# Half of two adds moved from VectorE to GpSimd in a graph-network kernel, with gathers, scatters and transposes reordered

## The chip, the cores and the metric

The kernel runs on one core of a Trainium2 chip. The metric is the device time of that core, in microseconds (us). TensorE is the matrix engine, VectorE and ScalarE work elementwise, GpSimd works elementwise and issues the indirect DMAs, SyncE issues the plain loads. Each engine runs its own list of instructions in order and meets the others only through semaphores.

## The reference

`x` holds 50000 nodes of 160 features (64 scalars and 32 vectors of 3), and there are 50000 edges. The features of one end of each edge are gathered, multiplied with the 32 edge features by four weight tensors, mapped by `Wm`, and added up per node at the edge's other end. A dense update and a layer norm over the nodes follow.

```python
row, col = (edge_index[0], edge_index[1])              # src, dst
s1 = jnp.einsum('ea,eb,abc->ec', xs, es, W1) * c1
s2 = jnp.einsum('eai,ebi,abc->ec', xv, ev, W2) * c2
out_s = (s1 + s2) * inv_sqrt2
v1 = jnp.einsum('ea,ebi,abc->eci', xs, ev, W3) * c3
v2 = jnp.einsum('eai,eb,abc->eci', xv, es, W4) * c4
out_v = (v1 + v2) * inv_sqrt2
messages = concat([out_s, out_v]) @ Wm + bm
agg = jax.ops.segment_sum(messages, row, num_segments=N_NODES)
ref = x + (concat([x, agg]) @ Wu + bu)
out = layernorm(x + ref)
```

Here `xs, xv` are the two parts of `x[col]`, `es, ev` those of the edge features, and `c1` to `c4` are constants. In `s2` a product is summed over the three components `i` of a vector: that sum is what the two adds of this case compute.

## The kernel before, in words

**Edge stage.** The edges go in 98 groups of 512, four tiles (`TILES`) of 128 edges each. Every engine runs the same series of slots (`run_slots`), and in slot s each works on groups at a fixed distance from s. No instruction is moved at run time: the order on an engine is the order in its `slot` function.

- GpSimd, slot s: four indirect gathers of group s+2 into `xg` (`gather`, line 304), and four indirect scatters of group s-3 that add rows of `summed` into the DRAM table `agg` (`scatter`, line 321). They come in the order two gathers, two scatters, two gathers, two scatters. Since an accumulating DMA reads and writes its row, a pair of scatters waits until all earlier scatters have landed (semaphore `scattered`, line 316). The first pair of a group also waits for `summed_copied` and `idx_step`, and the first gather for `t_ready` and `x_spread`, which say that `xg`'s older contents have been read.
- TensorE, slot s: `transpose_xv(s,1)` and `(s,2)`, `round_w1` and `round_w4` of group s-1, `messages` of s-2, `times_w3(s)`, `round_w4(s-1,1)`, `transpose_xs(s+1)` (line 623), `round_w2(s-1)` (line 648, waits for `parts_added`), `transpose_xv(s+1,0)` (line 631), `sum_same(s-2)` (lines 699 to 702), `round_y(s-1)` (lines 643 and 648).
- VectorE, slot s: `times_xs` (line 494), two tiny operations on row indices of group s-3 (`rows`, lines 534 and 543), `times_xv` 0 and 1 (line 506), `add_parts(s,0)` (line 524), `times_xv` 2, `add_parts(s,1)`, `times_y` (line 514). The multiplies read one operand from PSUM and one, `e_sb`, from SBUF. `add_parts` reads both from SBUF: it adds tiles 10 and 11 of `prod`, and in its second step tiles 14 and 15, to tiles 6 and 7 (128x1024 elements).
- ScalarE, slot s: copies from PSUM, the comparison of source rows (`find_apart`, `find_same`), and `spread_x(s+1)` (line 363) behind the gathers of that group.
- SyncE loads 2.5 MB of edge features for each group into `e_sb`, and the indices.

**Ahead of and behind it.** The table `agg` is filled at the start by 50 DMAs, and the first scatter waits for it. After the last scatter the node stage runs over 98 groups of nodes; the change does not touch it.

## Time and profile before

| what | value |
|---|---|
| median of 3 runs | 1972.01 us (1968.4 to 1972.53) |
| the profiled execution | 1972.53 us, its span 1970.9 us |
| VectorE busy | 1706.0 us (87%) |
| TensorE busy | 1594.3 us (81%) |
| GpSimd busy | 1141.2 us (58%) |
| ScalarE busy | 909.0 us (46%) |
| first scatter starts, last gather starts | 162.0 us, 1633.9 us |

The span is the time from the first to the last instruction in the trace, and 1.6 us of the device time lie outside it. The shares of busy time are means over three stages: filling (to about 160 us), the edge stage proper (to about 1700 us), and the node stage. Only the middle one is touched. On GpSimd, issuing an indirect DMA counts as busy; waiting for its data to land does not.

### The profile page before, as it was taken

The numbers are of one execution on the slowest core, as the hardware profiler recorded it, in microseconds if no ns is written. First come the engines' busy times: TensorE is split into PE (matmuls) and PEld (weight loads), VectorE is DVE, ScalarE is ACT, GpSimd is POOL, SyncE is SP. The second block draws the span as 40 slices with busy tenths as digits, with TensorE's granted clock in tenths as the row PEclk, the third lists the DMA queues.
The fourth block names the chain that finished last, engine by engine and source line by source line (L and its number), as shares of the span: only waits on it lengthen the run. The fifth ranks groups of instructions, "written<-read, shape, count | busy, mean of one in ns | idle before, by whom it ended". The sixth has DMA issues, their size and how long they took to land.

```text
span 1970.9 us, 36557 instructions
## 1 busy us (share of the span) xinstructions
PE 1594.3 (81%) x11180; PEld 941.7 (48%) x11180; DVE 1706.0 (87%) x1976; ACT 909.0 (46%) x1770; POOL 1141.2 (58%) x886
## 2 busy tenths in 40 slices
PE   2635888888888888888888888888888888499995
PEld 1312444444444444444444444444444444488884
DVE  3663999999899999999999999999999996299996
ACT  1302444444434444444445444444444444277775
POOL 3104777777666777777767666776777675322221
PEclk9866999999999999999999989999999999799997
DMA  8997777778777888777777877777787874599996
GB/s 245 374 372 236 236 233 231 226 224 238 218 225 224 236 235 236 236 233 227 226 224 231 239 225 224 234 236 233 231 233 227 233 237 109 149 400 391 390 386 218
DMA packets 192107, 490.82 MB, mean 249 GB/s; under 512 B 51924, under 2 KB 104212, under 8 KB 166994
## 3 DMA queue, kind: packets, MB, share of 16 engines
q1 hardware_dynamic: 108994, 381.38, 53.7%
q0 software_dynamic: 83088, 109.13, 26.3%
q8 instruction: 13, 0.21, 0.0%
q14 instruction: 12, 0.10, 0.0%
HBM read 393.52 MB, written 96.88 MB: 249 GB/s over the span
## 4 chain that ended last, share of the span: by engine, by line
DMA 43%; issue 22%; POOL 18%; DVE 6%; PE 3%; ACT 3%; SPq 3%; POOLq 1%; DVEq 1%; ACTq 0%
DMA agg<-summed,row_idx 32%; POOL agg L321 13%; DMA xg<-in_x_rows,dst_sb 6%; DMA agg<-start_rows 5%; POOL xg L304 5%; DVE stats L592 2%; ACT prod L450 2%; SPq L259 1%; DVE mv L598 1%; DVE rstd L585 1%; PE ps L623 1%; PE ps L648 1%; ACT spread L363 1%; DVE prod L574 1%; PE ps L631 0%
## 5 line engine op out<-in xcount | busy, mean ns | idle before, releaser
L321 POOL DMA_INDIRECT agg<-summed,row_idx x392 | 651.8, 1663 | 430.4 <-DMA agg<-summed,row_idx 279.6
L506 DVE TENSOR_TENSOR prod<-ps,e_sb 128x2048 f32<-128x2048 f32 x294 | 663.5, 2285 | 39.1 <-PE ps L648 30.4
L648 PE MATMUL ps<-prod,w_sb 128*32 128x512 f32 x2352 | 594.9, 620 | 1.0 <-DVE prod L514 0.8
L304 POOL DMA_INDIRECT xg<-in_x_rows,dst_sb x392 | 435.9, 1112 | 186.8 <-issue 121.5
L363 ACT ACTIVATE spread<-xg 128x1536 f32<-128x1536 f32 x98 | 145.6, 1486 | 593.1 <-DMA xg<-in_x_rows,dst_sb 578.6
L514 DVE TENSOR_TENSOR prod<-ps,e_sb 128x3072 f32<-128x3072 f32 x98 | 328.3, 3350 | 0.0
L494 DVE TENSOR_TENSOR prod<-ps,e_sb 128x2048 f32<-128x2048 f32 x98 | 224.1, 2286 | 71.0 <-ACT A_sb L369 47.6
L524 DVE TENSOR_TENSOR prod<-prod 128x1024 f32<-128x1024 f32 x196 | 240.7, 1228 | 15.3
L631 PEld LDWEIGHTS ps<-ident_sb,spread 128*128 128x128 f32 x1176 | 131.2, 146 | 181.6 <-issue 121.6
L744 PE MATMUL ps<-wux_a,prod 128*128 128x160 f32 x784 | 180.6, 312 | 36.2 <-DVE prod L574 32.4
L643 PE MATMUL ps<-prod,w_sb 128*32 128x512 f32 x1176 | 208.5, 606 | 0.0
L450 ACT ACTIVATE prod<-prod,shift_n,rstd 128x160 f32<-128x160 f32 x392 | 171.9, 509 | 55.9 <-DVE shift_n L587 55.9
L623 PE MATMUL ps<-ident_sb,xg 128*128 128x128 f32 x392 | 68.3, 300 | 158.9 <-DMA xg<-in_x_rows,dst_sb 157.3
L643 PE MATMUL ps<-prod,sum_sb 128*32 128x512 f32 x1176 | 189.4, 602 | 0.0
L631 PE MATMUL ps<-ident_sb,spread 128*128 128x128 f32 x1176 | 178.8, 290 | 9.8 <-DVE prod L514 5.8
L688 PE MATMUL ps<-wc_s,S_sb 128*128 128x160 f32 x784 | 180.8, 311 | 1.2 <-ACT S_sb L375 1.2
L699 PE MATMUL ps<-msg,same 128*128 128x161 f32 x392 | 107.9, 358 | 86.8 <-ACT msg L409 86.8
L745 PE MATMUL ps<-wux_b,prod 128*128 128x160 f32 x784 | 171.2, 300 | 0.0
L689 PE MATMUL ps<-wc_v,V_sb 97*128 97x160 f32 x784 | 170.9, 298 | 0.0
L342 POOL DMA_DIRECT2D out<-prod x98 | 53.3, 544 | 201.6 <-ACT prod L450 194.8
L393 ACT ACTIVATE apart<-row_sb,neg_src 128x256 f32<-128x256 int32 x392 | 166.3, 500 | 0.0
L688 PEld LDWEIGHTS ps<-wc_s,S_sb 128*128 128x128 f32 x784 | 124.7, 189 | 83.4 <-issue 81.3
(61 smaller groups left out, 1983.5 us busy)
## 6 DMA issues: line engine op xcount, KB each, us to landing
e_sb<-in_e_rep SPq DMA_DIRECT2D x98, 1536.0 KB, 8.6
e_sb<-in_e_rep SPq DMA_DIRECT2D x98, 1024.0 KB, 5.6
agg<-start_rows SPq DMA_DIRECT2D x50, 640.0 KB, 4.7
prod<-in_x_t SPq DMA_DIRECT2D x98, 320.0 KB, 5.8
prod<-agg SPq DMA_DIRECT2D x97, 320.0 KB, 5.3
out<-prod POOLq DMA_DIRECT2D x97, 320.0 KB, 5.5
row_sb<-in_src_row SPq DMA_DIRECT2D x98, 256.0 KB
xg<-in_x_rows,dst_sb POOLq DMA_INDIRECT x392
```

Source lines behind the costliest of these rows:

```text
L304: nc.gpsimd.indirect_dma_start(xg[g[1] % 2][:, q, :], None, x_rows, bass.IndirectOffsetOnAxis(dst_sb[g[1]][:, q:q + 1].bitcast(U32), 0)).t ...
L321: nc.gpsimd.indirect_dma_start(agg, bass.IndirectOffsetOnAxis(row_idx[g[1]][:, q:q + 1].bitcast(U32), 0), summed[g[1]][:, q // 2, q % 2 * ...
L450: last = nc.scalar.activation(on[b][0:parts, q * D:(q + 1) * D], yn[b][0:parts, q * D:(q + 1) * D], ACT.Identity, bias=shift_n[b % 2][0:pa ...
L494: nc.vector.tensor_tensor(prod[g[1] % 2][:, 0:4, :], ps[:, t_bank(g, 0), :].unsqueeze(1).to_broadcast([P, 4, GE]), e_sb[g[1] % 2][:, 0:4, ...
L506: nc.vector.tensor_tensor(prod[g[1] % 2][:, 4 + 4 * i:8 + 4 * i, :].rearrange("p (a b) e -> p a b e", b=2), ps[:, t_bank(g, 1 + i), :].uns ...
L514: nc.vector.tensor_tensor(prod[g[1] % 2][:, 16:22, :].rearrange("p (f i) e -> p f i e", f=2), ps[:, first:first + 2, :].unsqueeze(2).to_br ...
L524: nc.vector.tensor_tensor(total, total, prod[g[1] % 2][:, 10 + 4 * step:12 + 4 * step, :], ALU.add).then_inc(parts_added, 1)
L631: last = nc.tensor.transpose(ps[:, t_bank(g, 1 + i), q * P:(q + 1) * P], spread[:, q, i * P:(i + 1) * P], ident_sb[:, :])
L643: return nc.tensor.matmul(ps[32 * i:32 * i + 32, V_BANK, :], w, prod[g[1] % 2][:, tile, :], start=start, stop=stop)
L648: return nc.tensor.matmul(ps[32 * quarter:32 * quarter + 32, S_BANK, :], w[:, 32 * half:32 * half + 32], prod[g[1] % 2][:, tile, :], start ...
L688: nc.tensor.matmul(to, S_sb[g[1] % 2][:, q * P:(q + 1) * P], wc_s[:, :], start=True, stop=False)
L744: nc.tensor.matmul(to, xT[c[1]][:, q * P:(q + 1) * P], wux_a[:, :], start=True, stop=False)
```

## The change

The add over tiles 6 and 7 is split in two halves of 128x512. GpSimd takes tile 6, VectorE keeps tile 7, each with a semaphore of its own, and `round_w2` on TensorE waits for both. GpSimd's slot becomes: four gathers, two scatters, its first half-add, two scatters, its second half-add. On VectorE `times_xv(s,0)` goes ahead of the second index operation, `add_parts(s,0)` goes behind `times_xv(s,2)`, and `add_parts(s,1)` behind `times_y`. On TensorE `transpose_xv(s+1,0)` goes from behind `round_w2` to the end of the slot.

GpSimd, a new function and its slot:

```diff
+            def add_parts(g, step):
+                pool.wait_ge(multiplied, number(g) * USES + 3 + step)
+                if step:
+                    pool.wait_ge(parts_added_pool, number(g) * 2 + 1)
+                total = prod[g[1] % 2][:, 6, :]
+                nc.gpsimd.tensor_tensor(total, total, prod[g[1] % 2][:, 10 + 4 * step, :],
+                                        ALU.add).then_inc(parts_added_pool, 1)
...
-                for pair in range(2):
+                for q in range(TILES):
                     if live(2):
-                        gather(shift(s, 2), 2 * pair)
-                        gather(shift(s, 2), 2 * pair + 1)
-                    if live(-3):
-                        scatter(shift(s, -3), 2 * pair)
-                        scatter(shift(s, -3), 2 * pair + 1)
+                        gather(shift(s, 2), q)
+                if live(-3):
+                    scatter(shift(s, -3), 0)
+                    scatter(shift(s, -3), 1)
+                if live(0):
+                    add_parts(s, 0)
+                if live(-3):
+                    scatter(shift(s, -3), 2)
+                    scatter(shift(s, -3), 3)
+                if live(0):
+                    add_parts(s, 1)
```

VectorE, `add_parts` and the slot:

```diff
-                total = prod[g[1] % 2][:, 6:8, :]
-                nc.vector.tensor_tensor(total, total, prod[g[1] % 2][:, 10 + 4 * step:12 + 4 * step, :],
-                                        ALU.add).then_inc(parts_added, 1)
+                total = prod[g[1] % 2][:, 7, :]
+                nc.vector.tensor_tensor(total, total, prod[g[1] % 2][:, 11 + 4 * step, :],
+                                        ALU.add).then_inc(parts_added_dve, 1)
...
                     rows(shift(s, -3), 0)
+                if live(0):
+                    times_xv(s, 0)
+                if live(-3):
                     rows(shift(s, -3), 1)
                 if live(0):
-                    times_xv(s, 0)
                     times_xv(s, 1)
+                    times_xv(s, 2)
                     add_parts(s, 0)
-                    times_xv(s, 2)
+                    times_y(s)
                     add_parts(s, 1)
-                    times_y(s)
```

TensorE, `round_w2` and the slot:

```diff
-                pe.wait_ge(parts_added, number(g) * 2 + 2)
+                pe.wait_ge(parts_added_pool, number(g) * 2 + 2)
+                pe.wait_ge(parts_added_dve, number(g) * 2 + 2)
...
                     round_w2(before)
-                if live(1):
-                    transpose_xv(after, 0)
                 if live(-2):
                     sum_same(two_before)
                 if live(-1):
                     round_y(before, 0)
                     round_y(before, 1)
+                if live(1):
+                    transpose_xv(after, 0)
```

What the order of GpSimd's instructions is before, in one slot of the edge stage (`xg` is filled by a gather, `agg` by a scatter):

```order
L304 DMA xg<-in_x_rows,dst_sb 128x224 [waits x_spread,dst_in0,t_ready]
L304 DMA xg<-in_x_rows,dst_sb 128x224
L321 DMA agg<-summed,row_idx 51200x160 [waits scattered,summed_copied,idx_step]
L321 DMA agg<-summed,row_idx 51200x160
L304 DMA xg<-in_x_rows,dst_sb 128x224 x2
L321 DMA agg<-summed,row_idx 51200x160 [waits scattered]
L321 DMA agg<-summed,row_idx 51200x160
```

And the same slot in the changed kernel:

```order
L305 DMA xg<-in_x_rows,dst_sb 128x224 [waits x_spread,dst_in0,t_ready]
L305 DMA xg<-in_x_rows,dst_sb 128x224 x3
L330 DMA agg<-summed,row_idx 51200x160 [waits scattered,summed_copied,idx_step]
L330 DMA agg<-summed,row_idx 51200x160
L315 TENSOR_TENSOR prod<-prod 128x512 [waits multiplied]
L330 DMA agg<-summed,row_idx 51200x160 [waits scattered]
L330 DMA agg<-summed,row_idx 51200x160
L315 TENSOR_TENSOR prod<-prod 128x512 [waits parts_added_pool,multiplied]
```

Two gathers have left the place between the two pairs of scatters, a half-add stands there, and a second half-add stands behind the last scatter.

On TensorE, from `transpose_xs` to the first instruction of `round_y`, before:

```order
L623 MATMUL ps<-ident_sb,xg 128x128 x3
L669 ISA
L648 MATMUL ps<-prod,w_sb 32x512 [waits parts_added]
L648 MATMUL ps<-prod,w_sb 32x512 x3
L628 REGISTER_ALU
L617 REGISTER_ALU [waits x_spread]
L631 MATMUL ps<-ident_sb,spread 128x128 [waits multiplied]
L631 MATMUL ps<-ident_sb,spread 128x128 x3
L699 MATMUL ps<-msg,same 128x161 [waits same_done,msg_copied]
```

And in the changed kernel:

```order
L640 MATMUL ps<-ident_sb,xg 128x128 x3
L686 ISA
L665 MATMUL ps<-prod,w_sb 32x512 [waits parts_added_dve,parts_added_pool]
L665 MATMUL ps<-prod,w_sb 32x512 x3
L717 MATMUL ps<-msg,same 128x161 [waits same_done,msg_copied]
```

`round_w2` waits for two engines, and the transposes that stood behind it now come after `round_y`, just ahead of the next slot's own transposes.

## Rows read from the trace of the kernel before

**Rows 1.** Totals, 400 to 1600 us: busy time of each engine, granted clock, DMA.
```profile
400.00:1600.00 1200.00, 1036.58 (x7396) 553.63 (x7395) 1128.59 (x680) 549.61 (x982) 836.06 (x603) 0.98 0.79 231
```

**Rows 2.** Waits, 400 to 1600 us: total us, times, longest.
```profile
POOL agg L321 <- DMA agg<-summed,row_idx: 213.1, 116, 3.9
DVE prod L506 <- PE ps L648: 22.6, 51, 1.0
POOL xg L304 <- DMA agg<-summed,row_idx: 0.3, 1, 0.3
```

**Rows 3.** Timeline of GpSimd: start, duration, instruction, idle time before it.
```profile
699.55 1.61 POOL L321 DMA_INDIRECT agg<-summed,row_idx  x1 [0.64 <-issue]
701.47 1.60 POOL L321 DMA_INDIRECT agg<-summed,row_idx  x1 [0.30 <-PE ps L623]
703.37 1.02 POOL L304 DMA_INDIRECT xg<-in_x_rows,dst_sb  x1 [0.30 <-issue]
704.70 0.98 POOL L304 DMA_INDIRECT xg<-in_x_rows,dst_sb  x1 [0.30 <-issue]
707.50 1.61 POOL L321 DMA_INDIRECT agg<-summed,row_idx  x1 [1.82 <-DMA agg<-summed,row_idx]
709.42 1.58 POOL L321 DMA_INDIRECT agg<-summed,row_idx  x1 [0.30 <-issue]
...
715.57 1.61 POOL L321 DMA_INDIRECT agg<-summed,row_idx  x1 [1.96 <-DMA agg<-summed,row_idx]
```

**Rows 4.** The chain that ended last, 1003 to 1012 us: start, us, what.
```profile
1003.73 4.72 DMA agg<-summed,row_idx
...
1008.49 0.80 issue
1009.30 1.37 POOL agg L321
1010.66 0.55 issue
1011.22 5.74 DMA agg<-summed,row_idx
```

**Rows 5.** GpSimd's two lines: count, duration min/median/max in ns, first and last start.
```profile
L321 POOL DMA_INDIRECT agg<-summed,row_idx x392: 1542/1613/2647, 162.0 to 1703.9; - x196
L304 POOL DMA_INDIRECT xg<-in_x_rows,dst_sb x392: 943/1024/2032, 3.6 to 1633.9; - x196
```

**Rows 6.** Costliest groups on the page: busy us, mean ns | idle before, releaser.
```profile
L321 POOL DMA_INDIRECT agg<-summed,row_idx x392 | 651.8, 1663 | 430.4 <-DMA agg<-summed,row_idx 279.6
L506 DVE TENSOR_TENSOR prod<-ps,e_sb 128x2048 f32<-128x2048 f32 x294 | 663.5, 2285 | 39.1 <-PE ps L648 30.4
L304 POOL DMA_INDIRECT xg<-in_x_rows,dst_sb x392 | 435.9, 1112 | 186.8 <-issue 121.5
L524 DVE TENSOR_TENSOR prod<-prod 128x1024 f32<-128x1024 f32 x196 | 240.7, 1228 | 15.3
```

**Rows 7.** Timeline of GpSimd in the edge stage's end, with no gathers left.
```profile
1655.01 1.54 POOL L321 DMA_INDIRECT agg<-summed,row_idx  x1 [2.73 <-DMA agg<-summed,row_idx]
1656.86 1.54 POOL L321 DMA_INDIRECT agg<-summed,row_idx  x1 [0.30 <-issue]
1661.09 1.54 POOL L321 DMA_INDIRECT agg<-summed,row_idx  x1 [2.69 <-DMA agg<-summed,row_idx]
```

**Rows 8.** Timeline of GpSimd, gathers alone near the start, and the first slot with scatters.
```profile
8.81 0.94 POOL L304 DMA_INDIRECT xg<-in_x_rows,dst_sb  x1 [0.30 <-issue]
10.06 0.95 POOL L304 DMA_INDIRECT xg<-in_x_rows,dst_sb  x1 [0.30 <-issue]
...
167.08 0.98 POOL L304 DMA_INDIRECT xg<-in_x_rows,dst_sb  x1 [0.30 <-issue]
```

**Rows 9.** Timeline of VectorE, then of GpSimd, at 732 us.
```profile
731.61 1.23 DVE L524 TENSOR_TENSOR prod<-prod 128x1024 f32<-128x1024 f32 x1
...
732.29 2.03 POOL L321 DMA_INDIRECT agg<-summed,row_idx  x1 [2.16 <-DMA agg<-summed,row_idx]
```

**Rows 10.** Timeline of TensorE behind an idle stretch, and the same matmuls later.
```profile
1002.36 1.11 PE L623 MATMUL ps<-ident_sb,xg 128*128 128x128 f32 x4 [3.40 <-DMA xg<-in_x_rows,dst_sb]
1003.39 1.94 PE L648 MATMUL ps<-prod,w_sb 128*32 128x512 f32 x8
...
1011.68 1.07 PE L648 MATMUL ps<-prod,w_sb 128*32 128x512 f32 x8
```

**Rows 11.** Totals of 1001.5 to 1007.5 us and 1008 to 1030 us (columns as rows 1).
```profile
1001.50:1007.50 6.00, 5.14 (x21) 3.16 (x22) 5.87 (x4) 3.91 (x6) 4.77 (x4) 0.50 0.74 206
1008.00:1030.00 22.00, 21.21 (x161) 11.71 (x160) 19.89 (x14) 10.66 (x20) 13.63 (x10) 1.00 0.81 239
```

**Rows 12.** VectorE's second index operation, and who waited for it in the whole trace.
```profile
L543 DVE TENSOR_TENSOR row_idx<-moved,src_sb x98: 161/164/236, 101.8 to 1675.5; 128x4 int32<-128x4 f32 x98
...
  POOL agg L321: 4.8, 2
```

More of the change, by code:

```diff
@@ L157, in build @@
         nodes_out = [sem(f"nodes_out{b}") for b in range(M2)]
+        parts_added_pool = sem("parts_added_pool")
         pool_passed = sem("pool_passed")
@@ L184, in build @@
         multiplied = sem("multiplied")
-        parts_added = sem("parts_added")
+        parts_added_dve = sem("parts_added_dve")
         idx_step = sem("idx_step")
@@ L521, in add_parts @@
                 if step:
-                    dve.wait_ge(parts_added, number(g) * 2 + 1)
-                total = prod[g[1] % 2][:, 6:8, :]
-                nc.vector.tensor_tensor(total, total, prod[g[1] % 2][:, 10 + 4 * step:12 + 4 * step, :],
-                                        ALU.add).then_inc(parts_added, 1)
+                    dve.wait_ge(parts_added_dve, number(g) * 2 + 1)
+                total = prod[g[1] % 2][:, 7, :]
+                nc.vector.tensor_tensor(total, total, prod[g[1] % 2][:, 11 + 4 * step, :],
+                                        ALU.add).then_inc(parts_added_dve, 1)
             def rows(g, step):
```

## Prediction

> **What bounds the kernel now.** I read the totals of a long steady stretch first. From 400 to 1600 us VectorE is busy 1128.6 of 1200 us, 94%, TensorE 1036.6 us, GpSimd only 836.1 us [rows 1]. By shares alone VectorE would be the bound. The next view is the table of waits, and there one sees that GpSimd, the least busy of the three, pauses for one thing: 116 times, 213.1 us in all, for its own earlier scatters to land. For its gathers it waits for nobody (0.3 us), and VectorE waits a little for others [rows 2]. An engine that waits only for its own transfers sets its own pace.
>
> The timeline of GpSimd shows that pace. A pair of scatters starts at 699.55, 707.50 and 715.57 us, about 8 us apart: 1.92 us from the first scatter's start to the second's, 6.03 and 6.15 us from the second's to the next pair's [rows 3]. Most of these 6 us are the transfer: 4.72 and 5.74 us in the chain that ended last, then 0.8 us until the next pair starts [rows 4]. The two gathers fill 2.6 us of a wait that is there anyway, so today they are free. The period of a slot follows from the first scatter at 162.0 us and the last gather at 1633.9 us [rows 5]. The first slot with scatters has its last gather at 167.08 us [rows 8], and the last slot with gathers is 92 slots later: (1633.9 - 167.1) / 92 = 15.94 us, two pairs of 8 us.
>
> VectorE's work of a slot is 1128.6 us over 75.3 slots of 15.94 us, 15.0 us. It has 0.9 us to spare, so the two engines are close, and GpSimd is the one that is late. TensorE's work is 13.8 us in the same way.
>
> **What the change does to GpSimd, the term that decides.** I take GpSimd's slot as two stretches that follow each other.
>
> Stretch A, from the first scatter to the third. The instructions are scatter, scatter, half-add, and then the wait for both scatters. The half-add takes the gathers' place in the wait and is free there as long as it ends before the data has landed. So A is 1.9 us plus the time from the second scatter's start to the third's. That time has two ends in the trace: 6.15 us with edge loads and gathers in flight [rows 3], with single ones up to 1.9 + 5.74 + 0.8 = 8.4 us for the whole of A [rows 4]; and 1661.09 - 1656.86 = 4.23 us in the end of the stage, where no gathers and no edge loads are left [rows 7]. In the new order no gather comes behind the pair, but the edge loads stay. I take 5.5 us, nearer to the loaded end. A = 7.4 us, with ends 6.1 and 8.4 us.
>
> Stretch B, from the third scatter to the next slot's first. It holds two scatters, the second half-add and now four gathers, one behind the other on one engine. A scatter costs 1.663 us and 0.30 us of issue, a gather 1.112 and 0.30 us [rows 3, 6]. The half-add on GpSimd is in no row. Below, I bound it by VectorE's rate: 128x2048 takes 2285 ns and 128x1024 takes 1228 ns [rows 6], so a further 1024 elements cost 1.06 us and 512 elements would take 1228 - 528 = 700 ns. Above, I bound it by VectorE's 128x2048, 2.3 us, which has four times the elements. I take 1.23 us, the row of twice the elements, so half of VectorE's rate. B = 2 x 1.96 + (1.23 + 0.30) + 4 x 1.41 = 3.92 + 1.53 + 5.65 = 11.1 us. The fourth scatter must have landed too, but it was issued 9.1 us before the end of B and needs some 6 us, so its landing is hidden and B is pure issue. The low end is 2 x 1.91 by the scatter's median [rows 5], 0.70 + 0.30, and four gathers at the 1.25 us of the start [rows 8]: 9.8 us. The high end is 3.92 + 2.6 + 5.65 = 12.2 us.
>
> The new period is 7.4 + 11.1 = 18.5 us against 15.94, 2.56 us more. The reason in one sentence: two gathers leave a wait in which they cost nothing, and stand with an add in a stretch that has no wait.
>
> The Trainium skill, in GPSIMD Engine Reference, section Performance versus the Vector engine, gives 4497 ns for a 2048-element add on GpSimd and 2293 ns on VectorE; an estimate by that page for 512 elements is 1.12 us, which would make the period 0.1 us shorter. No row here shows such an add. VectorE's 2285 ns agrees.
>
> **VectorE.** Two adds of 1.23 us become two of 0.70 us: 1.06 us less of a slot's 15.0 us. It saves nothing, since VectorE is already ahead of GpSimd; it will only wait more. The second index operation is now up to 2.3 us later, behind a multiply. GpSimd's first scatter needs it, but waited for it only twice, 4.8 us, in the whole trace [rows 12]. It costs nothing.
>
> **TensorE.** `round_w2(s)` now waits for GpSimd's second half-add, the last instruction of its slot. Behind it in TensorE's queue stand `sum_same`, `round_y` and the moved transposes, for which VectorE's next multiplies wait, and VectorE's `times_xs(s+2)` waits for `round_w2(s)` itself. The loop back to GpSimd is long: from those multiplies to the half-adds of slot s+2, which come two periods later, 37 us, and the path needs `round_w2` to the transposes (some 5.3 us of TensorE) and three multiplies (6.9 us). So this wait makes TensorE and VectorE follow GpSimd and adds no time of its own.
>
> It does make TensorE idle in one piece: 18.5 - 13.8 = 4.7 us a slot. After an idle stretch of 3.40 us eight of the `round_w2` matmuls took 1.94 us instead of 1.07 [rows 10], and the granted clock was 0.50, the 1.2 GHz level, for 1001.5 to 1007.5 us, and 1.00, that is 2.4 GHz, from 1008 us on [rows 11]. If 6.8 us of each slot ran at the low level, the slot's work on TensorE would grow by 3.4 us to 17.2 us, still under 18.5. I cost it at nothing; the cover is gone if most of the slot ran at the low level.
>
> **The shared port.** A scatter that starts at 732.29 us takes 2.03 us, not 1.61, and a VectorE add with both inputs in SBUF runs from 731.61 to 732.84 us over its start [rows 9]: the GpSimd instruction is stretched by most of what is left of the add. The means of 1.663 and 1.112 us against medians of 1.613 and 1.024 us [rows 5, 6] contain this, 2 x 4 instructions with 0.05 and 0.09 us each, 0.55 us a slot. With the adds half as long perhaps 0.25 us of it goes; but GpSimd's own adds read SBUF and may now collide. I leave both out.
> The Trainium skill, in SBUF — State Buffer, section Who interferes with whom, has a VectorE instruction with two SBUF inputs contend with GpSimd's reads and takes descriptor generation to be spared. By that rule the 0.55 us would not exist and the period would not move with VectorE's adds; rows 9 speak against it, and the measurement decides.
>
> **The sum.** The slots with gathers and scatters are 93 (s = 3 to 95), and each gets 2.56 us longer: 238 us. In the filling the half-adds lie in waits of tens of us, and behind the last gather the pairs stay 6.1 us apart [rows 7], which covers the few adds left; both at zero, give or take 5 us. The profiled execution took 1972.5 us, half a microsecond from the median of 1972.01. 1972.5 + 238 = 2210 us. Both low ends give a period of 15.9 us and 1969 us, both high ends 20.6 us and 2406 us.
>
> **Rivals.**
> - The same chain with a dear add or undiminished landing, period 19.4 to 20.6 us: 2294 to 2406 us. For it speaks that the two engines meet at a port; against it, that no gather lies behind the first pair.
> - The same chain with a landing near the 4.2 us and a cheap add, period above 16.0 to 17.5 us: 1980 to 2118 us. For it speaks rows 7; against it, that the DMA engines are 79% busy with the edge loads and the rest [rows 1].
> - TensorE becomes the bound at its low clock. With a whole slot at 0.50 its work is 27.6 us: 1972.5 + 93 x 11.7 = 3060 us. It decides from about 10 us of low clock in a slot on (13.8 + 5 > 18.5). Against it: the low level ended after some 7 us of work.
> - Faster: VectorE sets the pace now, and GpSimd's landing waits are slack that takes both adds and both gathers. Then the period falls by VectorE's 1.06 us: 1972.5 - 93 x 1.06 = 1874 us. For it speaks the 94%. It decides only if A + B stays below 15.9 us, which is both low ends together; against it is that the second wait (1.96 us before 715.57) is too short for 2.6 us of gathers and 1.5 us of add.
> - The adds run, but nothing moves, since A and B both sit at the low end: 1969 us.
>
> **How the numbers follow.** The forecast (period 17.5 to 19.4 us, 2118 to 2294 us) has 0.54, the dear chain 0.20, the cheap chain 0.17, TensorE 0.03, faster 0.04, no change 0.02. What lies within 0.2% of the median counts as no change, about what three runs here can tell apart. So slower is 0.54 + 0.20 + 0.17 + 0.03 = 0.94. The range leaves out TensorE, faster, no change, and the outer parts of the two chains, some 0.1: 2070 to 2370 us.
>
> **What would show it.** In the trace after, the time from a slot's first scatter to its third should be near 7.4 us, with a wait for the scatters of about 2 us behind the half-add, and from the third to the next first near 11.1 us with no wait over 0.3 us before the first scatter. VectorE's busy share should fall to about 14/18.5, 76%, with its new idle time put down to TensorE, and TensorE should wait for GpSimd's add at `round_w2`, with low clock behind it in part of the slots. The prediction is wrong in its mechanism if GpSimd still waits for landings ahead of a slot's first scatter, or if the period stays near 16 us; wrong in a size if the half-add is far from 1.23 us.

## The result and the profile after

The changed kernel takes 2096.86 us, median of 4 runs (2091.78 to 2110.05), against 1972.01 us before: a ratio of 1.0653 with a 95% interval of 1.0621 to 1.0686. It is 125 us slower. The forecast was 2210 us, 238 us slower, with a range of 2070 to 2370. The profiled execution took 2112.58 us, span 2110.8 us, 140 us more than the profiled one of before; it is 16 us longer than the median, so a little of the stretches below is its own. Here and below a ratio leaves out executions more than 1.5% above the fastest of the same kernel, so where the times spread (e2, e10, e12) it need not be the quotient of the medians.

Busy time on the page of the changed kernel, with its three GpSimd lines and VectorE's half-add, which answer to [rows 6]:

```profile
PE 1648.6 (78%) x11180; PEld 987.9 (47%) x11180; DVE 1647.6 (78%) x1976; ACT 911.8 (43%) x1770; POOL 1333.6 (63%) x1082
...
L330 POOL DMA_INDIRECT agg<-summed,row_idx x392 | 623.8, 1591 | 399.9 <-DMA agg<-summed,row_idx 245.9
...
L305 POOL DMA_INDIRECT xg<-in_x_rows,dst_sb x392 | 399.3, 1019 | 146.3 <-issue 101.9
L315 POOL TENSOR_TENSOR prod<-prod 128x512 f32<-128x512 f32 x196 | 360.7, 1840 | 18.0 <-DVE prod L521 18.0
...
L539 DVE TENSOR_TENSOR prod<-prod 128x512 f32<-128x512 f32 x196 | 194.3, 991 | 0.0
```

VectorE is busy 58 us less and sits idle more. A scatter takes 1591 ns where it took 1663, a gather 1019 ns where it took 1112. The timeline of GpSimd, one whole slot from one first scatter to the next (start, duration, instruction, idle time before it), answers to [rows 3]:

```profile
914.23 1.63 POOL L330 DMA_INDIRECT agg<-summed,row_idx  x1 [0.30 <-issue]
916.16 1.57 POOL L330 DMA_INDIRECT agg<-summed,row_idx  x1 [0.30 <-issue]
917.21 1.86 POOL L315 TENSOR_TENSOR prod<-prod 128x512 f32<-128x512 f32 x1
920.36 1.56 POOL L330 DMA_INDIRECT agg<-summed,row_idx  x1 [1.29 <-DMA agg<-summed,row_idx]
922.23 1.55 POOL L330 DMA_INDIRECT agg<-summed,row_idx  x1 [0.30 <-issue]
923.23 1.84 POOL L315 TENSOR_TENSOR prod<-prod 128x512 f32<-128x512 f32 x1
925.24 1.29 POOL L305 DMA_INDIRECT xg<-in_x_rows,dst_sb  x1 [0.16 <-issue]
926.83 0.98 POOL L305 DMA_INDIRECT xg<-in_x_rows,dst_sb  x1 [0.30 <-issue]
928.12 0.95 POOL L305 DMA_INDIRECT xg<-in_x_rows,dst_sb  x1 [0.30 <-issue]
929.37 0.95 POOL L305 DMA_INDIRECT xg<-in_x_rows,dst_sb  x1 [0.30 <-issue]
930.63 1.62 POOL L330 DMA_INDIRECT agg<-summed,row_idx  x1 [0.30 <-issue]
```

Both stretches of the prediction are there. Stretch A (914.23 to 920.36) ends with a wait for the scatters. Stretch B (920.36 to 930.63) is issue without a gap, and the first scatter of the next slot waits for nothing. From the starts on the timeline, over the groups of scatters 8 to 90, I worked out the means that the rest of the text uses:

| kernel | period | A | B | second to third scatter | median time |
|---|---|---|---|---|---|
| before | 15.92 us | 8.07 | 7.85 | 6.15 | 1972 |
| forecast | 18.5 | 7.4 | 11.1 | 5.5 | 2210 |
| after | 17.46 | 7.21 | 10.25 | 5.28 | 2097 |

93 slots of 1.54 us more are 143 us, close to the 140 us between the two profiled executions. So the two stretches lie where the prediction had them, and the size was off by a factor of 1.9 (238 us against 125). The waits of the changed kernel, 400 to 1700 us (total us, times, longest), answer to [rows 2]:

```profile
PEld ps L665 <- POOL prod L315: 181.8, 67, 6.1
POOL agg L330 <- DMA agg<-summed,row_idx: 178.6, 74, 4.4
PE ps L665 <- POOL prod L315: 166.5, 58, 5.8
DVE prod L521 <- PE ps L648: 99.2, 46, 3.5
```

GpSimd waits for landings, now once a slot. TensorE waits for GpSimd's half-add at `round_w2`, and VectorE for the transposes behind it.

### The profile page after: what moved, and what is told of

Read it like the earlier page. It is cut to its first block, busy times and chain, and to the rows that moved or that the text cites. A ratio compares the mean times of both kernels' runs of the same rounds, so it can differ in the third digit from the quotient of the medians.

```text
span 2110.8 us, 37127 instructions
## 1 busy us (share of the span) xinstructions
PE 1648.6 (78%) x11180; PEld 987.9 (47%) x11180; DVE 1647.6 (78%) x1976; ACT 911.8 (43%) x1770; POOL 1333.6 (63%) x1082
## 4 chain that ended last, share of the span: by engine, by line
issue 23%; POOL 20%; DMA 18%; PE 16%; DVE 11%; ACT 3%; another core or an unknown queue 3%; SPq 2%; DVEq 1%; POOLq 1%; ACTq 0%
DMA agg<-summed,row_idx 13%; POOL agg L330 9%; POOL xg L305 7%; POOL prod L315 5%; DVE prod L521 4%; DMA agg<-start_rows 4%; PE ps L665 4%; PE ps L660 3%; PE ps L717 2%; DVE stats L609 2%; PE ps L648 2%; ACT prod L465 2%; PE ps L718 1%; PE ps L719 1%
## 5 line engine op out<-in xcount | busy, mean ns | idle before, releaser
L665 PE MATMUL ps<-prod,w_sb 128*32 128x512 f32 x2352 | 624.5, 665 | 335.5 <-POOL prod L315 246.3
L330 POOL DMA_INDIRECT agg<-summed,row_idx x392 | 623.8, 1591 | 399.9 <-DMA agg<-summed,row_idx 245.9
L305 POOL DMA_INDIRECT xg<-in_x_rows,dst_sb x392 | 399.3, 1019 | 146.3 <-issue 101.9
L315 POOL TENSOR_TENSOR prod<-prod 128x512 f32<-128x512 f32 x196 | 360.7, 1840 | 18.0 <-DVE prod L521 18.0
L432 ACT ACTIVATE summed<-ps 128x644 f32<-128x644 f32 x98 | 69.3, 707 | 541.2 <-PE ps L720 460.3
L665 PEld LDWEIGHTS ps<-prod,w_sb 128*32 128x32 f32 x2352 | 105.9, 112 | 378.9 <-POOL prod L315 267.3
L660 PE MATMUL ps<-prod,w_sb 128*32 128x512 f32 x1176 | 214.4, 617 | 0.0
L539 DVE TENSOR_TENSOR prod<-prod 128x512 f32<-128x512 f32 x196 | 194.3, 991 | 0.0
L390 ACT ACTIVATE S_sb<-ps 128x512 f32<-128x512 f32 x98 | 58.6, 598 | 253.4 <-remote 147.5
```

Of the source, the lines that this page charges most:

```text
L305: nc.gpsimd.indirect_dma_start(xg[g[1] % 2][:, q, :], None, x_rows, bass.IndirectOffsetOnAxis(dst_sb[g[1]][:, q:q + 1].bitcast(U32), 0)).t ...
L315: nc.gpsimd.tensor_tensor(total, total, prod[g[1] % 2][:, 10 + 4 * step, :], ALU.add).then_inc(parts_added_pool, 1)
L330: nc.gpsimd.indirect_dma_start(agg, bass.IndirectOffsetOnAxis(row_idx[g[1]][:, q:q + 1].bitcast(U32), 0), summed[g[1]][:, q // 2, q % 2 * ...
L539: nc.vector.tensor_tensor(total, total, prod[g[1] % 2][:, 11 + 4 * step, :], ALU.add).then_inc(parts_added_dve, 1)
L660: return nc.tensor.matmul(ps[32 * i:32 * i + 32, V_BANK, :], w, prod[g[1] % 2][:, tile, :], start=start, stop=stop)
L665: return nc.tensor.matmul(ps[32 * quarter:32 * quarter + 32, S_BANK, :], w[:, 32 * half:32 * half + 32], prod[g[1] % 2][:, tile, :], start ...
```

## The experiments

All ratios are against the kernel before, timed on the same chip. "Period" and the stretches are means over the groups of scatters 8 to 90 of the profiled execution, as above.

### Which part of the change costs: e1, e2, e3

**e1_gathers_together** is the kernel before with the gathers moved and nothing else:

```diff
-                for pair in range(2):
-                    if live(2):
-                        gather(shift(s, 2), 2 * pair)
-                        gather(shift(s, 2), 2 * pair + 1)
-                    if live(-3):
-                        scatter(shift(s, -3), 2 * pair)
-                        scatter(shift(s, -3), 2 * pair + 1)
+                for q in range(TILES):
+                    if live(2):
+                        gather(shift(s, 2), q)
+                for q in range(TILES):
+                    if live(-3):
+                        scatter(shift(s, -3), q)
```

> The kernel before with one edit: in each slot GpSimd issues its four gathers first and then its four scatters; both adds stay whole on VectorE. My theory (GpSimd's chain sets the pace): first to third scatter 7.2 us as in the changed kernel, third to next first is pure issue, 2 x 1.9 + 4 x 1.33 = 9.1 us, so a period of 16.3 to 16.6 us against 15.94, and 1972 + 93 x 0.35 to 0.65 = 2005 to 2032 us. Rival: moving the gathers is nearly the whole loss, then the time is near 2097 us. Rival: VectorE sets the pace, then nothing changes, 1972 us.

Measured: 2095.32 us, ratio 1.0662 (1.0608 to 1.0716), period 17.22 us with A = 7.77 and B = 9.45. The first rival won by its number: moving the gathers alone costs as much as the whole change, so the adds and the two new orders together net nothing. That does not make the adds free: e4 below is this kernel with the half-adds put in, and it takes 77 us more. My theory was 63 us short at the upper end of its range. It had B nearly right (9.1), but took A over from the changed kernel. Here the first scatter takes 2.17 us in the mean instead of 1.61. Rows of the timelines of GpSimd and of VectorE show why:

```profile
913.97 2.67 POOL L321 DMA_INDIRECT agg<-summed,row_idx  x1 [0.30 <-issue]
...
913.92 1.23 DVE L523 TENSOR_TENSOR prod<-prod 128x1024 f32<-128x1024 f32 x1
```

The scatter starts 0.05 us into a VectorE add of 1.23 us and is 1.06 us longer than the usual 1.61. The third gather is stretched as well (1.39 us in the mean; at 910.54 us it took 1.87, over the add that runs from 910.36 us). This is the collision of [rows 9]. Here the first scatter takes over 1.7 us in 45 of the 82 slots. It goes with VectorE's adds without exception: in the traces of all 14 kernels, between 200 and 1600 us, every scatter over 1.7 us and every gather over 1.1 us starts while such an add runs.

**e2_adds_behind_pairs** is the changed kernel with the gathers back in pairs and a half-add behind each pair:

```diff
+                for pair in range(2):
+                    if live(2):
+                        gather(shift(s, 2), 2 * pair)
+                        gather(shift(s, 2), 2 * pair + 1)
+                    if live(0):
+                        add_parts(s, pair)
+                    if live(-3):
+                        scatter(shift(s, -3), 2 * pair)
+                        scatter(shift(s, -3), 2 * pair + 1)
```

> The changed kernel with GpSimd's slot as two gathers, half-add, two scatters, two gathers, half-add, two scatters. My theory: a half-add costs GpSimd about 1.14 us net and now lies in the wait for landings behind each pair (about 1.5 us of wait there in the kernel before), so it is nearly free: period 15.9 to 16.3 us, 1965 to 2005 us. Rival: the adds cost GpSimd wherever they stand, 2 x 1.14 x 93 = 212 us over 1972, near 2180 us. Rival: VectorE was the bound before, then its shorter adds now show and the time falls to 1874 to 1930 us.

Measured: 1980.28 us over 10 runs (1959.65 to 1996.43), ratio 1.0056 (1.0026 to 1.0087), period 15.78 us in the profiled run, which was the fastest of the ten. The theory held: with gathers and adds in the waits for landings, GpSimd carries both half-adds for under 1% of the time. Its own issue fills the wait almost exactly, since from the second scatter to the third most slots take 5.6 or 5.7 us. The rivals "adds cost GpSimd wherever they stand" (2180 us) and "VectorE was the bound" (1874 to 1930 us) are out.

**e3_both_adds_in_wait** moves the second half-add alone:

```diff
                 if live(0):
                     add_parts(s, 0)
+                    add_parts(s, 1)
                 if live(-3):
                     scatter(shift(s, -3), 2)
                     scatter(shift(s, -3), 3)
-                if live(0):
-                    add_parts(s, 1)
```

> The changed kernel with one edit: GpSimd's second half-add stands directly behind its first, in the wait between the two pairs of scatters, and no longer behind the last scatter. My theory: that wait of 2.4 us takes most of the second add, so the stretch from the third scatter to the next first loses its 1.14 us and the period falls from 17.46 to about 16.4 us: 2097 - 93 x 1.05 = 2000 us, between 1990 and 2020. Rival: TensorE's wait for the second half-add is what costs; then the time falls too, but the wait of GpSimd ahead of its third scatter stays at 2.4 us. Rival: the place of the add does not matter, 2097 us.

Measured: 2084.76 us, ratio 1.0587 (1.0558 to 1.0615), period 17.15 us, A = 7.56, B = 9.59. Expected were 2000 us. The medians are only 12 us apart, 0.13 us a slot; between the two profiled executions it is 0.31 of the 1.05 us. A grew by 0.35 us, since two adds outlast the shortest landings: from the second scatter to the third it is now 4.7 us at least. B fell by 0.66 us only, by a new wait. The timeline of GpSimd in this kernel:

```profile
907.85 1.56 POOL L330 DMA_INDIRECT agg<-summed,row_idx  x1 [0.30 <-issue]
...
913.58 0.95 POOL L305 DMA_INDIRECT xg<-in_x_rows,dst_sb  x1 [0.31 <-issue]
915.96 1.63 POOL L330 DMA_INDIRECT agg<-summed,row_idx  x1 [1.44 <-DMA agg<-summed,row_idx]
```

With the add gone from its end, B's issue ends 7.0 us after the fourth scatter's start, and in half of the slots that scatter takes 7.9 us or more from its start until the next pair may go. In the changed kernel B's issue is 8.4 us from there and just covers it. So the second half-add cost B 0.66 us and not its own 1.13, because the landing was next in line.

### Whether VectorE is a bound: e5, e7

**e5_dve_adds_half** is the kernel before with VectorE's adds cut to tile 7:

```diff
-                total = prod[g[1] % 2][:, 6:8, :]
-                nc.vector.tensor_tensor(total, total, prod[g[1] % 2][:, 10 + 4 * step:12 + 4 * step, :],
+                total = prod[g[1] % 2][:, 7, :]
+                nc.vector.tensor_tensor(total, total, prod[g[1] % 2][:, 11 + 4 * step, :],
```

> The kernel before with one edit: VectorE's two adds cover tile 7 only (128x512 elements); tile 6 is not summed by anybody, which leaves that part of the computation out. All orders as before. My theory: GpSimd's chain sets the pace, so VectorE's 1.06 us less of work in a slot gives nothing by itself; only the GpSimd issues that start during an add are stretched less. Period 15.92 to about 15.6 us, 1940 to 1968 us. Rival: VectorE sets the pace, then the period falls by 1.06 us and the time to about 1870 us.

Nobody adds tile 6 here, so that part of the result is left out. Measured: 2012.19 us, ratio 1.0194 (1.0151 to 1.0237), period 16.47 us. VectorE does 1.06 us less in each slot and the kernel gets slower. That VectorE sets the pace is refuted. My "equal or a little faster" missed too: GpSimd's waits for landings, 400 to 1650 us, have grown from 221.8 us in the kernel before to 292.5,

```profile
POOL agg L321 <- DMA agg<-summed,row_idx: 292.5, 120, 6.0
```

with a longest of 6.0 us against 3.9 in [rows 2]. From the fourth scatter to the next slot's first it now takes up to 10.2 us where 8.0 was the most. So the landing time is not a property of the scatter alone: only VectorE's work was changed, and it moved. What moves it was the next question.

**e7_before_small_loads** is the kernel before with the edge loads cut to one tile each:

```diff
-                sp.dma_start(e_sb[g[1] % 2][:, 0:4, :], e_rep[number(g), :, 0:4, :].unsqueeze(0).to_broadcast([32, 4, 4, GE])
+                n = 1 if at_least(g, 2) else 4
+                sp.dma_start(e_sb[g[1] % 2][:, 0:n, :], e_rep[number(g), :, 0:n, :].unsqueeze(0).to_broadcast([32, 4, n, GE])
...
-                sp.dma_start(e_sb[g[1] % 2][:, 4:ET, :], e_rep[number(g), :, 4:ET, :].unsqueeze(0).to_broadcast([32, 4, ET - 4, GE])
+                n = 1 if at_least(g, 2) else ET - 4
+                sp.dma_start(e_sb[g[1] % 2][:, 4:4 + n, :], e_rep[number(g), :, 4:4 + n, :].unsqueeze(0).to_broadcast([32, 4, n, GE])
```

> The kernel before with the same small edge loads (from the third group on one tile per load, the rest of that input left out). Theory: landing is what GpSimd waits for, so with landings near 4.5 us its own issue, 13.2 us a slot, is no longer the bound and VectorE's 15.0 us of work with small gaps is: period 15.3 to 15.6 us, 1915 to 1945 us, and VectorE near 97% busy. Rival: gathers behind the pair set the landing time, then nothing changes, 1968 us. Rival: the period falls to 13.5 us, if VectorE's work can still be packed, 1750 us.

Measured: 1885.83 us, ratio 0.9565 (0.9535 to 0.9594), period 15.29 us. The period came out at the low edge of the theory's 15.3; the time is 29 us below its range because the filling, too, lost some 20 us (the first scatter at 140.4 us, not 162.0). Totals of 400 to 1550 us, columns as in [rows 1]:

```profile
400.00:1550.00 1150.00, 1001.89 (x7339) 543.14 (x7327) 1116.48 (x676) 552.08 (x970) 923.27 (x599) 0.99 0.51 103
```

VectorE is busy 1116 of 1150 us, 97%, against 94% in [rows 1], and GpSimd no longer waits for any landing in this stretch. Here VectorE is the bound. The kernel before thus loses some 0.6 us a slot to landings behind edge loads, and VectorE's own limit lies that close below.

### What sets the landing: e4, e11, e6, e8, e9

**e4_pe_dve_order_back** gives TensorE and VectorE their old orders and leaves GpSimd as changed:

```diff
                 if live(-1):
                     round_w2(before)
+                if live(1):
+                    transpose_xv(after, 0)
...
                     rows(shift(s, -3), 0)
+                    rows(shift(s, -3), 1)
                 if live(0):
                     times_xv(s, 0)
-                if live(-3):
-                    rows(shift(s, -3), 1)
-                if live(0):
                     times_xv(s, 1)
-                    times_xv(s, 2)
                     add_parts(s, 0)
-                    times_y(s)
+                    times_xv(s, 2)
                     add_parts(s, 1)
+                    times_y(s)
```

> The changed kernel with the orders of TensorE and VectorE as before (the transposes directly behind round_w2, both index operations together, the adds ahead of the last multiplies); GpSimd's slot stays as changed. My theory: these two engines follow GpSimd, so nothing changes, 2097 us within 10. Rival: the moved transposes keep VectorE's multiplies waiting (99 us of VectorE's waits in the trace after are for them); then the time falls by tens of us.

Measured: 2172.67 us, ratio 1.1051 (1.1023 to 1.1078), 76 us slower than the changed kernel. It is also e1 with the adds split between the two engines and nothing else, and e1 took 2095.32 us on the same chip: the half-adds cost 77 us here, 0.85 us a slot. B grew from 9.45 to 10.25 by them; in A the first scatter is no longer stretched (1.63 us instead of 2.17), but the third comes 0.58 us later behind the second. Against the changed kernel the period is 18.07 us: B is unchanged at 10.25, A grew from 7.21 to 7.82, all of it between the second scatter and the third (5.28 to 5.88). My "these two engines follow, so nothing changes" is wrong by 76 us.

**e11_pe_order_back** puts only TensorE's order back, the transposes directly behind `round_w2` (the first three lines of the diff above).

> The changed kernel with TensorE's order alone as before (transposes directly behind round_w2); GpSimd and VectorE as changed. The two orders together were worth 76 us. Theory: VectorE's order decides, since its multiplies and its index operation release the loads, and TensorE's order shifts nothing: 2097 us within 15. Rival: the transposes' place shifts VectorE's multiplies and with them the loads: most of the 76 us, near 2170 us.

Measured: 2102.89 us, ratio 1.0678 (1.0626 to 1.073), within 6 us of the changed kernel, and the intervals of the two ratios overlap. TensorE's order is worth next to nothing, as I had expected. By subtraction VectorE's order is the larger part of the 76 us; it was not put back alone, so this part is argued.

**e6_after_small_loads** and **e8_old_orders_small_loads** are the changed kernel and e4, each with the small edge loads of e7.

> The changed kernel with nearly no edge loads: from the third group on each of the two loads brings one tile instead of 4 and 6, so later groups are computed with old edge features in the other tiles (that part of the input is left out). Theory: how long a pair of scatters takes to land depends on the edge loads in flight. Then second to third scatter is 4.2 to 4.6 us in every slot instead of 4.2 to 7.3, the first stretch 6.2 us, the other stays at 10.25: period 16.4 to 16.6 us instead of 17.46, some 2000 to 2015 us. Rival: the landing depends on the gathers in the queue alone; then the period stays at 17.46 and the time near 2097.

> The changed kernel with the orders of TensorE and VectorE as before, and the small edge loads (from the third group on one tile per load, the rest of that input left out). It asks why those two orders were worth 76 us. Theory: they only shift the edge loads against the scatters, since the loads are released by VectorE's multiplies; without the loads the two kernels are then equal, within 10 us of the changed kernel with small loads. Rival: the orders lengthen a path through TensorE, VectorE and ScalarE to GpSimd; then most of the 76 us stays.

Measured: e6 took 1995.91 us, ratio 1.0122 (1.0091 to 1.0153), e8 2053.55 us, ratio 1.0414 (1.0382 to 1.0447). In e6 every slot has 4.1 to 4.3 us from the second scatter to the third, where the changed kernel has 4.2 to 7.3; A is 6.15, B 10.27, the period 16.42. The edge loads make the spread of landing times, as the theory had it. Two slots of the changed kernel itself show the same, each for the 4 us behind its second scatter (last column GB/s, before it the DMA engines' share). The third scatter came 5.23 us behind the second in the first slot, and 4.20 us in the other:

```profile
898.79:902.79 4.00, 4.00 (x30) 2.67 (x24) 4.00 (x3) 1.44 (x5) 2.89 (x2) 1.00 0.90 236
916.16:920.16 4.00, 3.88 (x33) 2.29 (x33) 2.46 (x3) 3.27 (x7) 2.90 (x2) 1.00 0.56 95
```

But e8 kept its distance, 58 us, with 4.98 us in the mean and 4.3 to 5.5 by slot. That spoke for the rival, a longer path, until I looked at what else was in flight. Totals of the time in which the pair is landing, two slots of e8 and then two of e6 (columns as above):

```profile
912.60:916.80 4.20, 4.20 (x35) 2.60 (x34) 4.20 (x2) 4.20 (x8) 2.88 (x2) 1.00 0.65 102
929.70:933.60 3.90, 3.90 (x32) 2.30 (x31) 3.90 (x2) 3.90 (x8) 2.91 (x2) 1.00 0.65 112
```

```profile
899.10:902.60 3.50, 3.50 (x30) 1.90 (x28) 3.50 (x3) 3.50 (x7) 2.90 (x2) 1.00 0.49 48
915.50:919.10 3.60, 3.60 (x26) 2.51 (x20) 3.60 (x3) 3.34 (x5) 2.88 (x2) 1.00 0.49 46
```

Twice the traffic. SyncE's issues say whose: the load of 256 KB of source rows, which VectorE's second index operation releases. It is issued with the second scatter in e8 (at 912.61 us, the scatter started at 912.58),

```profile
912.19 0.33 SPq L228 DMA_DIRECT2D src_sb<-in_src_idx  x1
912.61 0.38 SPq L229 DMA_DIRECT2D row_sb<-in_src_row  x1
```

and behind the landing in e6 (at 902.70 us, the scatter started at 899.12 and the third one at 903.33):

```profile
902.70 0.39 SPq L229 DMA_DIRECT2D row_sb<-in_src_row  x1
```

**e9_row_loads_later** tests that reading. It is e8 with the index loads behind the edge loads on SyncE:

```diff
-                if live(1):
-                    load_src(shift(s, 1))
                 if live(2):
                     load_e(shift(s, 2))
+                if live(1):
+                    load_src(shift(s, 1))
```

> The kernel of the run before (changed kernel, old orders of TensorE and VectorE, small edge loads, that input left out from the third group on) with one more edit: SyncE issues the index loads of the next group (256 KB of source rows) behind the edge loads of the slot, not ahead. In that run the row load is issued at 912.61 us, 0.03 us behind the start of the second scatter at 912.58, and the pair lands 0.8 us later than in the run with the new orders, where it is issued behind the landing. Theory: what is in flight beside the pair sets the landing, and the orders only shift it; then second to third scatter goes from 4.98 to 4.2 us, the period from 17.07 to 16.4 and the time from 2054 to about 1996 us. Rival: the old orders lengthen a path through the engines; then the time stays near 2054 us.

Measured: 2018.79 us, ratio 1.024 (1.0192 to 1.0289). The row load is now issued at 909.19 us, ahead of the pair, and the timeline of GpSimd reads:

```profile
909.35 1.63 POOL L332 DMA_INDIRECT agg<-summed,row_idx  x1 [0.31 <-issue]
911.28 1.58 POOL L332 DMA_INDIRECT agg<-summed,row_idx  x1 [0.30 <-issue]
912.32 1.86 POOL L317 TENSOR_TENSOR prod<-prod 128x512 f32<-128x512 f32 x1
915.49 2.01 POOL L332 DMA_INDIRECT agg<-summed,row_idx  x1 [1.31 <-DMA agg<-summed,row_idx]
```

From the second scatter to the third it is 4.2 us in the mean as well (4.23), so the whole 0.75 us of landing is gone with the index loads moved, while the orders of all the other engines stayed. The period fell only to 16.71, not to 16.4, and the time by 35 us of the 58: the third scatter now takes 1.84 us in the mean (2.01 in the row) instead of 1.57, and B is 10.55 instead of 10.15. It now starts while VectorE's half-add runs:

```profile
915.38 0.69 DVE L541 TENSOR_TENSOR prod<-prod 128x512 f32<-128x512 f32 x1
```

0.27 us in 93 slots are 25 us, and e9 is 23 us above e6. So with small loads both parts of the 58 us are found: the row load beside the pair, and the add over the third scatter. With the full edge loads, where the two orders are worth 76 us, the index loads were not moved in this order, so there it is argued from e8 and e9.

### Tries for a faster kernel: e10, e12

Both have e2's order on GpSimd. **e10_pairs_old_orders** adds the old orders of TensorE and VectorE (the diff of e4), **e12_pairs_row_loads_later** the later index loads (the diff of e9).

> Full computation: GpSimd's slot as two gathers, half-add, two scatters, twice, with the orders of TensorE and VectorE as in the kernel before. Theory: GpSimd's own issue here is 15.2 us a slot and hides landings up to 5.66 us from the second scatter's start, so the phase of the loads matters less than in the changed kernel (where the old orders cost 76 us): 1965 to 2000 us. Rival: the old orders cost tens of us here too, since half-adds now come from a late engine and TensorE's round_w2 with the transposes behind it waits: above 2010 us.

> Full computation, a try for a faster kernel: the changed kernel with GpSimd's slot as two gathers, half-add, two scatters, twice, and SyncE's index loads behind the edge loads. Theory: some landings get shorter, but GpSimd's issue of 15.2 us and VectorE's work of about 14 to 15 us leave little: period 15.5 to 15.9 us, 1945 to 1985 us. Rival: the index loads now wait behind the edge loads' waits and come too late for ScalarE's comparison of rows: above 2000 us.

Measured: e10 2008.49 us, ratio 1.0171 (1.0117 to 1.0226), period 16.39 us; e12 2001.9 us over 12 runs (1971.51 to 2031.52), ratio 1.0042 (1.0006 to 1.0078). Neither beats the kernel before. e10's result lies between its two cases: the old orders cost 28 us here by the medians (23 by the ratios) against 76 in e4, so the wait that is filled with issue takes up part of the longer landings, not all. e10 is also e5 with the missing half-adds put on GpSimd, each behind two gathers, and its ratio is no higher (1.0171 against 1.0194): two half-adds a slot in these waits cost nothing that shows. e12's times fall into the ranges of both its cases, five of twelve from 1971 to 1989 us and the others from 2000 to 2032. Its ratio does not differ from e2's 1.0056, so moving the index loads gave nothing in this order of GpSimd; what they would give in the changed kernel's order is open. I have no version that beats both kernels.

## Why the prediction was right or wrong, point by point

- **The bound before: right.** GpSimd's chain of scatters sets the pace (e5: less work on VectorE gives nothing), and VectorE is close behind (e7: 15.29 us against 15.92, where the prediction had 15.0 us of work).
- **Stretch A, 7.4 us forecast, 7.21 measured: right in the mean, wrong in kind, and partly by luck.** I treated the landing as one number, 5.5 us from the second scatter to the third. It is 5.28 us in the mean, but from 4.2 to 7.3 us by slot, and 4.2 us flat without edge loads (e6). The mean is what it is through the two new orders, which I had put at nothing: with the old orders it is 5.88 us and A 7.82 (e4).
- **Stretch B, 11.1 us forecast, 10.25 measured: wrong in size.** This is the largest part of the miss, 0.85 of 1.04 us a slot. It has two causes. The half-add was put at 1.23 + 0.30 us. It starts 1.00 us into the scatter ahead of it (922.23 to 923.23), and from that scatter's start to the first gather's it is 3.01 us, where plain issue is 1.88 (1.58 and 0.30 us, the scatter at 709.42 in [rows 3]). So it costs 1.13 us, not 1.53, although its own duration reads 1.84: 0.40 us. The gathers were put at 1.41 us and the scatters at 1.96; by their new durations they cost 1.32 and 1.89 us: 4 x 0.09 + 2 x 0.07 = 0.5 us. The two make 0.9 us, about B's miss.
- **The shared port, left out of the sum: the wrong choice.** The second cause is just this. I had found 0.55 us of stretches a slot, guessed that 0.25 would go, and left it out. The means fell from 1663 to 1591 ns and from 1112 to 1019 ns, 4 x (0.07 + 0.09) = 0.66 us a slot, some 60 us in all. e1 shows the other side: with full adds on VectorE and the gathers together, its first scatter takes 2.17 us in the mean, 1.63 in e4. By the rule that the prediction cites from the Trainium skill (SBUF — State Buffer, section Who interferes with whom) such an add spares descriptor generation, and no scatter would be longer for it. The measurement decides again.
- **The half-add: dearer in the sum than on the chip.** The sum has it at 1.53 us a slot, 142 us. Between e1 and e4, the two kernels that differ by the split alone, it is 77 us, since the shorter adds give back part of its price; and in e2 and e10 it is near nothing.
- **GpSimd's own adds collide the other way: named, not priced, and seen.** VectorE's half-add took 682 ns in the median, close to the 700 worked out, but up to 3079 ns and 991 in the mean. A tiny index operation with both inputs in SBUF took 1.35 us where others take 0.15: it ended at 901.71 us, 0.03 us behind GpSimd's add. VectorE had the time to spare. The add of GpSimd and two rows of VectorE after:

```profile
899.84 1.84 POOL L315 TENSOR_TENSOR prod<-prod 128x512 f32<-128x512 f32 x1
...
900.36 1.35 DVE L558 TENSOR_TENSOR row_idx<-moved,src_sb 128x4 int32<-128x4 f32 x1
...
919.91 0.15 DVE L558 TENSOR_TENSOR row_idx<-moved,src_sb 128x4 int32<-128x4 f32 x1
```

- **VectorE's new order "costs nothing": wrong, by tens of us to the good.** e4 shows 76 us for both engines' orders, e11 at most some 6 us of it for TensorE's. e8 and e9 show how such an order can count: the index operation sets SyncE's load of source rows free at another time, and an add stands over another scatter. I asked only which engine waits for the moved instruction, not which transfer it releases and what that collides with.
- **VectorE's share: too low.** From 400 to 1600 us it is busy 988 of 1200 us, 82%, where 76% were forecast, since the period grew less and its half-adds take 0.99 us, not 0.70.
- **TensorE: it follows, as forecast.** It idles ahead of `round_w2` (3.78 us before 908.79 in the profile after), runs it in 1.93 us instead of 1.07, and the granted clock falls from 0.98 to 0.93 over the steady stretch. B is issue without a gap and A ends with a wait for landings, so none of this shows in the period.
- **The sum: right in direction and reason, off in each of its parts.** The runs take the 125 us apart in three steps. Moving the gathers costs 127 us (e1), where the sum without its half-add has 1.03 us a slot, 96 us; the first scatter, 0.55 us longer beside a full add, is in none of its terms. Splitting the adds costs 77 us (e4 against e1), where the sum has 142. The two new orders give back 76 us (the changed kernel against e4), where the sum has nothing. That the changed kernel comes out where e1 does is two steps of nearly one size and opposite signs. The time of 2097 us and the period of 17.46 us lie in the stated range of 2070 to 2370 us, near its low end, but in the part of the cheap chain (1980 to 2118 us, chance 0.17) and not in the forecast's own 2118 to 2294. That rival's add is the right one (1.13 us), its landing of 4.2 us is not (5.28 in the mean), and without the gain from the orders the time would have been e4's 2173 us.

## What to carry to other kernels

Work that an engine issues while it waits for its own transfers is free up to the length of that wait. The same work behind the wait costs its issue time, less what the next wait would have taken anyway (e3: 0.66 us of a half-add's 1.13); so move nothing out of such a wait, even for a sum of instructions that stays the same. Measure the parts of a change one by one: here the whole equalled one part, and the other two hid each other. The time of a transfer is no constant: list what other loads an instruction releases, and check on the timeline whether they now fly beside the transfer that the chain waits for. A duration taken as a mean over collisions goes stale when the change removes what collides; take the median as the floor and the rest as a term of its own.

## What the runs showed of the hardware that I had not expected

- An accumulating indirect scatter of 128 rows of 640 bytes allowed the next pair 4.2 us after its start with 46 to 48 GB/s in flight (e6) and in a slot of the changed kernel with 95 GB/s; 5.0 us where a load of 256 KB was issued with it (e8, 102 to 112 GB/s); and up to 7.3 us in the changed kernel and 8.4 in e4, with the edge loads.
- GpSimd's 128x512 f32 add starts some 1.0 us into the scatter ahead of it and shows 1.85 us; behind a gather in e2 it shows 1.28 us. Its net price on the issuing engine was 1.13 us.
- Every indirect scatter over 1.7 us and every gather over 1.1 us (medians of before 1.61 and 1.02) started while VectorE added two SBUF tiles, in all 14 traces between 200 and 1600 us.
- A VectorE operation on 128x4 elements with both inputs in SBUF took 1.35 us instead of 0.15 beside a GpSimd add, and ended with it.
- Taking 1.06 us a slot of work from VectorE, which was 94% busy, made the kernel 1.9% slower.
